# The first weight chunk loaded whole, x's first tiles off SyncE's queue, two zero products fewer

### What does this kernel compute?

```python
def _gemma_mlp(x, gate_w, up_w, down_w):
    g = jnp.einsum('bsh,hi->bsi', x, gate_w)
    u = jnp.einsum('bsh,hi->bsi', x, up_w)
    return jnp.einsum('bsi,ih->bsh', jax.nn.gelu(g, approximate=True) * u, down_w)

# layer 1: the two best of 8 experts by softmax(cond_8), weighted, plus a shared one
out = sum_e dense_w[:, e] * _gemma_mlp(x, skill_gate[e], skill_up[e], skill_down[e])
h = out + _gemma_mlp(x, shared_gate, shared_up, shared_down)

# layer 2: one expert picked from the last token of h
logits = gelu(h[:, -1, :] @ Wp1 + bp1) @ Wp2 + bp2
sel = argmax(softmax(logits))
r = gelu(h @ W1[sel] + b1[sel]) @ W2[sel] + b2[sel]
return x + h + 0.3 * (r @ Wo + bo)
```

### Which lines change?

Gate and up of the first chunk are loaded whole (256 KB each, 1 KB rows) as the first two transfers of SyncE's queue. x's tile 0 moves to ScalarE's queue as its third transfer, behind tiles 1 and 2; tile 3 stays on GpSimd's. The tiles are turned in the order 1, 2, 3, 0. `WARM` goes from 4 to 3, which is two 128x512 zero products fewer, and `idle_product` from 4 to 3, one 128x256 zero product fewer.

```diff
-    WARM = 4
+    WARM = 3
...
-        first_loaded = {p: sem(f"first_loaded_{p}") for p in ("g", "u")}
...
-        def load_first(eng, piece, src, i, loaded):
-            eng.dma_start(block_of_first(w_raw, piece, i),
-                          src[:, i * P:(i + 1) * P].rearrange("(k p) n -> p k n", p=P)).then_inc(loaded, 16)
...
-        TILE_ORDER = (1, 0, 2, 3)
+        TILE_ORDER = (1, 2, 3, 0)
...
-            load_first(sp, "g", shared_gate, 0, first_loaded["g"])
-            load_x_tile(sp, 0)
-            load_first(sp, "g", shared_gate, 1, w_loaded[0][0])
-            load_first(sp, "u", shared_up, 1, w_loaded[0][1])
+            for i, src in enumerate((shared_gate, shared_up)):
+                sp.dma_start(w_raw[:, 0, i * KH:(i + 1) * KH, :],
+                             src[:, 0:CW].rearrange("(k p) n -> p k n", p=P)).then_inc(w_loaded[0][i], 16)
             load_x(sp, 0, 0)
...
-            for i in (1, 2):
+            for i in (1, 2, 0):
                 load_x_tile(sc, i)
-            load_first(sc, "u", shared_up, 0, first_loaded["u"])
...
-            hi_block("u", 0, first_loaded["u"], first_hi_done["u"])
+            hi_block("u", 0, w_loaded[0][1], first_hi_done["u"])
...
-            ve.wait_ge(first_loaded["g"], 16)
+            ve.wait_ge(w_loaded[0][0], 16)
...
             turn_x(1)
-            idle_product(4)
+            idle_product(3)
```

### Where does the old version spend its time?

One profiled execution on the slowest core, in us unless ns is written; L12 is line 12 of the kernel. 1 busy time (PEld: TensorE's weight loads), 2 busy tenths in 40 slices (PEclk: granted clock), 3 DMA queues, 4 the chain that ended last, 5 costly groups with the idle time before them and its releaser, 6 DMA issues.

```text
span 424.7 us, 6423 instructions
## 1 busy us (share of the span) xinstructions
PE 420.6 (99%) x1920; PEld 348.2 (82%) x1920; DVE 354.8 (84%) x638; ACT 290.6 (68%) x534; POOL 13.4 (3%) x27
## 2 busy tenths in 40 slices
PE   8999999999999999999999999999999999999997
PEld 5888888888888888888888788888888888888897
DVE  3888888898888989888888898889889886569996
ACT  2876586676867777676776978778687774666530
POOL 1900000000000000000100000000000000000000
PEclk9999999999999999999999999999999999999999
DMA  7667211202111120221212112621111000005495
GB/s 228 185 123 209 60 40 49 76 27 72 52 49 52 49 76 25 63 63 44 69 50 60 41 49 75 142 71 51 49 51 50 1 2 0 2 0 114 135 262 198
DMA packets 47522, 32.02 MB, mean 75 GB/s; under 512 B 20385, under 2 KB 45601, under 8 KB 47489
## 3 DMA queue, kind: packets, MB, share of 16 engines
q1 hardware_dynamic: 44784, 28.98, 24.3%
q10 hardware_dynamic: 1936, 1.58, 1.2%
q0 software_dynamic: 768, 1.06, 0.9%
HBM read 27.41 MB, written 4.20 MB: 74 GB/s over the span
## 4 chain that ended last, share of the span: by engine, by line
PE 97%; DMA 2%; SPq 0%; DVE 0%; issue 0%
PE turn L1283 64%; PE acc L1283 32%; DMA xo<-in_x_dram 2%; SPq L347 0%; PE acc L1460 0%; SPq L344 0%; DVE xo L1215 0%; PE acc L1376 0%; PE acc L1384 0%; PE turn L1384 0%
## 5 line engine op out<-in xcount | busy, mean ns | idle before, releaser
L1283 PE MATMUL turn<-xT_hi,w_lo 128*128 128x512 f32 (+1 forms) x368 | 140.2, 381 | 0.0
L1283 PE MATMUL turn<-xT_lo,w_hi 128*128 128x512 f32 (+1 forms) x368 | 139.8, 380 | 0.0
L1283 PE MATMUL turn<-xT_hi,w_hi 128*128 128x512 f32 (+1 forms) x368 | 139.8, 380 | 0.0
L912 DVE TENSOR_TENSOR h_lo<-h,h_hi 128x512 fp32r<-128x512 f32 x96 | 66.1, 689 | 35.1 <-ACT h_hi L659 34.6
L1283 PEld LDWEIGHTS turn<-xT_hi,w_lo 128*128 128x128 f32 x368 | 69.2, 188 | 13.9 <-DVE kept L972 0.5
L1283 PEld LDWEIGHTS turn<-xT_hi,w_hi 128*128 128x128 f32 x368 | 69.2, 188 | 13.1
L1283 PEld LDWEIGHTS turn<-xT_lo,w_hi 128*128 128x128 f32 x368 | 69.2, 188 | 12.9
L1283 PE MATMUL acc<-h_lo,w_hi 128*128 128x512 f32 x192 | 74.7, 389 | 0.0
L1283 PE MATMUL acc<-h_hi,w_lo 128*128 128x512 f32 x192 | 74.7, 389 | 0.0
L1283 PE MATMUL acc<-h_hi,w_hi 128*128 128x512 f32 x192 | 74.7, 389 | 0.0
L659 ACT ACTIVATE h_hi<-h 128x512 fp32r<-128x512 f32 x96 | 60.3, 628 | 6.5 <-DVE h L902 6.5
(11 more groups left out here) (167 smaller groups left out, 453.1 us busy)
## 6 DMA issues: line engine op xcount, KB each, us to landing
w_raw<-n_L_cond_skill_gate_dram SPq DMA_DIRECT2D x16, 256.0 KB, 3.0
w_raw<-in_L_cond_skill_up_dram SPq DMA_DIRECT2D x16, 256.0 KB, 2.9
w_raw<-n_L_cond_skill_down_dram SPq DMA_DIRECT2D x16, 256.0 KB, 2.7
w_raw<-_L_cond_shared_down_dram SPq DMA_DIRECT2D x8, 256.0 KB, 2.7
w_raw<-_L_cond_shared_gate_dram SPq DMA_DIRECT2D x7, 256.0 KB, 3.0
w_raw<-in_L_cond_shared_up_dram SPq DMA_DIRECT2D x7, 256.0 KB, 3.0
xo<-in_x_dram SPq DMA_DIRECT2D x3, 512.0 KB, 5.0
f_raw<-in_x_dram SPq DMA_DIRECT2D x16, 64.0 KB, 2.3
```

Source lines behind the costliest of these rows:

```text
L912: ve.tensor_tensor(h_lo[:, m % RING, :], h32[:, m % 2, :], h_hi[:, m % RING, :].bitcast(fp32), ALU.subtract).then_inc(h_split, 1)
L1283: ins = pe.matmul(o, l, r, start=start and i == 0, stop=stop and i == len(passes) - 1, skip_group_check=True)
```

### How fast was the old version?

| what | value |
|---|---|
| median of 3 runs (lowest to highest) | 426.54 us (426.10 to 427.59) |
| the profiled execution, its own time | 426.62 us |
| the profiled execution, span in the trace | 424.7 us |
| TensorE busy | 420.6 us (99% of the span) |
| VectorE busy, ScalarE busy | 354.8 us (84%), 290.6 us (68%) |
| chain that ended last | TensorE 97%, DMA 2% |
| data moved, 2 to 3, 3 to 4, 5 to 6, 8 to 9 us | 200, 390, 109, 383 GB/s |
| ScalarE's copy of the turned x for the first pass | starts at 6.33 us, takes 0.60 us |
| VectorE's low part of up's first block | starts at 8.35 us, the first of three blocks in 1.30 us |
| issue of the 512 KB load of x's first half | 2.81 us, fifth on SyncE's queue |

### Faster or slower?

About level: a run takes 0.20% more time than it did.

The changed kernel took 427.86 us (median of 20 runs, 426.29 to 429.19) against 426.95 us before (median of 20 runs beside them, 425.83 to 427.75): 1.0020 times the time, 95% interval 1.0011 to 1.0028. It is slower by about 0.9 us. The median hides a wide spread: four of the 20 executions took 426.29 to 426.36 us, four 427.16 to 427.55, and twelve 427.8 us or more, where none of the 20 before did. Of the 52 further executions of the kernel before that were taken beside the experiments, one took 429.37 us, and one of 469.06 us, in which the granted clock was 0.852, is left out of the ratios; the rest took 427.38 us at most.

What follows compares the result with a forecast made beforehand. TensorE, busy 99% of the span, was taken to bound the kernel. 0.4 us from the first tile plus 0.2 us from the wait that goes, less about 0.1 us for late operands, gave 0.5 us: 426.0 us, range 425.3 to 427.1 us.

Steps and rivals of the forecast that it cites:

- TensorE bounds the kernel, and only the first 10 us count: Whole kernel: TensorE is busy 99% of the span and never stops from about 10 us, so only earlier time can pay.
- An earlier x alone is worth about 0.2 us: Load of x's first half: TensorE is busy until about 10.06 us and the load holds it only 0.21 us more.
- The turning ends near 6.1 us, 0.4 us earlier: Turning of x's second half: tile 0 lands at 5.3 to 5.8 us, so the gain is 0.4 us, not 0.9.
- The 0.1 us that was taken off for late operands of the first tile: First tile: operands that come late take about 0.1 us off the summed gain.
- Two zero products fewer free TensorE earlier, at no price: Start, ahead of the turning: zero products took 0.45 us each; two fewer free TensorE about 0.9 us earlier.
- strongest way to the other side: x's last tile lands after 6.5 us, TensorE idles between turns, first tile runs slow 2 to 3 us more: about 428 us.
- The chance of 0.10 for slower by over 0.3%: Whole kernel: chance given to a slower result, 0.10, beside 0.12 for faster by over 0.3%.
- the class that was given 0.78: Whole kernel: a time within 0.3% of the kernel before, chance 0.78.
- An earlier first tile moves the rest forward: First 10 us: what is gained there moves the rest forward one for one; 0.4 us from the first tile.

### Why was the prediction wrong?

It forecast 426.0 us and no measurable change; measured were 427.86 against 426.95 us, 0.2% slower (1.0011 to 1.0028).

**The main cause.** With two of the eight large zero products gone, TensorE was ready at 3.75 us for tiles of x that the new loads brought at about 4.7, 5.7 and 6.2 us. It idled among the turns, and then ran the first six of the first tile's twelve passes at half rate: starts 0.43 us apart up to 10.21 us, against 0.23 us before. That cost 1.29 us in the trace. The turning of x's first half, from which on TensorE never stops, began 1.36 us later. That the idle time leads to the loss is shown by two cures and two controls: with the changed loads kept and only the zero products put back, the kernel took 426.54 us; with two zero products set into the idle stretches, 426.58 us; with the same two products set behind the turning and the idle stretches left, 427.75 us; and with all eight products but TensorE held idle until tile 3 was there, 428.37 us. So it is the idle time ahead of the first tile that costs, not the number of products, and not the later data by themselves: in the kernel with the products put back the first tile started as late as in the changed one (7.52 and 7.51 us), at no cost. Neither half of the change is slower alone; together they are. The slow passes themselves stand in one trace, that of an execution of 427.81 us; that the other long executions lost their time in the same way is inferred from their times.

**TensorE bounds the kernel, and only the first 10 us count.** Right: the spans differ by 1.3 us, and 1.36 us are lost by the start of the turning of x's first half.

**An earlier x alone is worth about 0.2 us.** The mechanism held, and the size was read too small: x's first half landed at about 8.8 us instead of 10.23 (9.5 was forecast), and the wait for it went, which from start to start was 0.37 us and not 0.21. The profiled executions of the kernels with changed loads and quick passes start the turning of x's first half at 10.14 to 10.47 us, against 10.27 us before: the later first pass takes the gain back. It can't be told from nothing in the times (ratio 0.9994, 0.9985 to 1.0003).

**The turning ends near 6.1 us, 0.4 us earlier.** This is the first step that failed. In the changed kernel's trace the turning ended at 6.94 us, and the first pass started 0.44 us later, not 0.4 us earlier. Tile 2 was assumed there at 4.1 us and held TensorE until 4.71; tile 3, put at 5.1 us, held it until 5.68; tile 0 was put at 5.3 to 5.8 us and took 4.5 us from its issue near 1.7 us, to 6.2. The times of tiles 2 and 3 were carried over from a kernel in which 128 KB of weights had been issued by 1.3 us, to one in which it was 512 KB; only tile 0 had been given a delay, and too small a one. The Trainium skill (DMA: Bandwidth & Descriptors, "Issuing engines are not separate DMA queues") says that transfers started by different engines interleave on the same 16 DMA engines; tile 3, whose queue and issue time were not changed, took 4.4 us instead of 3.8, which agrees. The 0.1 us that was taken off for late operands of the first tile was not there: with the products put back its first ten passes took 2.38 us, as before.

**Two zero products fewer free TensorE earlier, at no price.** This is the step that failed most. TensorE was indeed free 0.84 us earlier (0.9 was forecast). But the sum counted the products as time and nothing else, and gave the first tile's passes the rate of before; the loss of that rate, 1.29 us in the trace, had no term. The forecast did name the slow rate as its strongest way to the other side, at about 428 us, but only for a last tile of x that lands after 6.5 us. It landed at about 6.2 us, and the slow rate came all the same: in the traced execution for certain, and by their times probably in most of the twelve of 20 at 427.8 us or more. The chance of 0.10 for slower by over 0.3% shows how little weight it had; the measured 0.2% falls into the class that was given 0.78, by its size and not by its mechanism. The tell was in the forecast's own numbers: TensorE free about 0.9 us before 4.59 us, and data at 4.1 to 5.8 us. The Trainium skill (TensorE: Matmul & The Clock Gate, Part 1) says that the clock is set by how busy TensorE has been, and that the point of the rise varies from run to run; both agree with these runs, the second in that after the same eight zero products the turns from 4.59 us on ran slowly in the kernel before (eight in 1.91 us) and quickly in the one with the products put back (four in 0.78 us).

**An earlier first tile moves the rest forward.** This holds only with the earlier load of x's first half, which the forecast had counted on. With only the zero products taken out and the old loads, the first tile ended a microsecond earlier in the trace, TensorE then waited 1.31 us for x's first half, and the kernel took 426.46 us, ratio 0.9999.

### What carries over to other kernels?

In this kernel products on zeros at the start bought the rate of the first real products. So count such products as part of the chain, and take one away only if the data that the real ones need are already there; if they are not, put the products into the idle stretches between the arrivals, where two of them cost nothing that could be measured here (426.58 us). When a change brings one of two parallel chains in earlier (x's first half here), ask first what the other chain does at that moment, and what the larger transfers ahead do to the small ones that it needs. When the times of one kernel spread over 3 us, as here, a single profile shows only one of its cases: look at every execution's time before a trace is taken for the rule.

### What did the runs show of the hardware that was not expected?

- Two idle stretches of 0.29 us each, 0.58 us in all, went with a TensorE at 1.2 columns per ns until about 10.2 us in the profiled execution, 9 us after its first product; in the kernel before, the passes from 7.38 us on started 0.23 us apart.
- It depends on the execution: an idle stretch of 0.68 us at 5.4 us, one of 1.15 us ahead of the turning, and two of 0.35 and 0.67 us among the turns did no harm in executions whose turns ran at the quick rate (four turns in 0.78 us, eight in 1.07 us, the last four in 0.94 us). What decides it between executions of one kernel was not tried and stays open.
- The granted clock stood at 1.00 in the stretches of slow passes as in those of quick ones in the traced execution of 427.81 us. In seven other executions its mean was 0.996, and all seven took 427.86 us or more. Eight of the twelve long executions of the changed kernel had 1.000.
